# Reordering a fused attention and expert kernel: score tiles, late copies and fillers

### What is the reference?

```python
# x: (1, 256, 256), ctx: (1, 4096, 256), all float32
x = x + softmax(layernorm(x) @ ctx.T) @ ctx             # cross attention, no scale
q, k, v = split(layernorm(x) @ w_attn.T, 3)             # 16 heads of 16, causal, ALiBi bias
x = x + concat(softmax(q @ k.T / 4 + bias) @ v) @ w_proj.T
n = layernorm(x)                                        # 8 experts, 32 tokens each
top_vals, token_idx = top_k((n @ Wg.T).T, 32)           # each expert takes its 32 best tokens
g = n[token_idx]
y = (silu(g @ W1.T) * (g @ W3.T)) @ W2.T * softmax(top_vals)
x = x + scatter_add(y, token_idx)
```

### Which lines change?

ScalarE copies keys chunk i ahead of values chunk i-3. The last six score tiles run as three of block 0, then three of block 1. Eight fillers ahead of block 1's second transpose for the router go, and each router round has three in place of four. The mean of the gate weights is computed in block 0's attention. Block 1's first keys are copied by VectorE in place of ScalarE. ScalarE copies block 1's values one unit later. Block 0's projection, its addition and its statistics move later in the order; block 1's first half of the projection moves earlier, and the last unit's two heads go to two PSUM banks, copied by ScalarE and VectorE. The second half of the output is stored in two parts, the last from ScalarE's queue.

```diff
-TILES = [(i, b) for i in range(6) for b in range(TB)] + [(6, 0), (7, 0), (6, 1), (7, 1)]
+TILES = [(i, b) for i in range(NCH - 3) for b in range(TB)] + [(i, b) for b in range(TB) for i in range(NCH - 3, NCH)]
 LAST_TILE = [max(n for n, (_, b) in enumerate(TILES) if b == block) for block in range(TB)]
 WARM_BEFORE_NORM_0 = 7
-WARM_BEFORE_NORM_2 = 8
-WARM_PER_ROUND = 4
+WARM_PER_ROUND = 3
 NU0, NU1 = NG, 2 * NG
-ACT_COPIES = (1, 3, 5, 7)
+ACT_COPIES = (1, 3, 5)
...
+        def last_unit_to(s):
+            heads, _ = heads_of(1, NU1 - 1)
+            g, j = heads[s] // 4, heads[s] % 4
+            return aprobsT[:, g % 2, j, 1:3], at_bank[1][1 - s][:, 0:2 * P].rearrange("p (m q) -> p m q", m=2)
         def copies_before(n):
...
                 sync.dma_start(wup_sb[:, 4 * g:4 * g + 4], w_up[:, 4 * g:4 * g + 4]).then_inc(wup_loaded[g], 16)
-            for h in range(2):
-                sync.wait_ge(x_final, TB * (h + 1))
-                cols = slice(h * P, (h + 1) * P)
-                sync.dma_start(out[:, :, cols], x_out[:, :, cols]).then_inc(out_stored, 16)
-            sync.wait_ge(out_stored, 16 * 2)
+            sync.wait_ge(x_final, TB)
+            sync.dma_start(out[:, :, 0:P], x_out[:, :, 0:P]).then_inc(out_stored, 16)
+            sync.wait_ge(x_final, TB + 1)
+            sync.dma_start(out[:, 0, P:C], x_out[:, 0, P:C]).then_inc(out_stored, 16)
+            sync.wait_ge(out_stored, 16 * 3)
...
             shift_of(0)
-            keep_scores(LAST_TILE[0] + 1)
+            for n in range(LAST_TILE[0] + 1, LAST_TILE[1]):
+                keep_scores(n)
             lo_of(0)
...
                                         ALU.mult).then_inc(q_odd_ready, 1)
+            def keys_1():
+                dve.wait_ge(k_in_psum, 2)
+                nc.vector.tensor_copy(k_plain[:, 0, P:T], k1_ps[0]).then_inc(k_plain_ready, 1)
...
             norm_apply(1, 1, xn1_ready)
+            dve.wait_ge(wg_mean_in_psum, 1)
+            nc.vector.tensor_tensor(wg_centred[:, :, :], wg_mean_ps.unsqueeze(1).to_broadcast([P, KC, E]),
+                                    wg_sb[:, :, :], ALU.add).then_inc(wg_ready, 1)
             spread_sums(0, 0)
...
             odd_queries_1(0)
+            keys_1()
             copy_transposed(0, 3, aprobsT0_ready)
...
             spread_sums(0, 1)
-            add_projected(0)
-            dve.wait_ge(wg_mean_in_psum, 1)
-            nc.vector.tensor_tensor(wg_centred[:, :, :], wg_mean_ps.unsqueeze(1).to_broadcast([P, KC, E]),
-                                    wg_sb[:, :, :], ALU.add).then_inc(wg_ready, 1)
             bias_and_copy(6, 4)
             bias_unit(1, 7)
+            add_projected(0)
+            take_sums(0, 1)
+            normalize_y(0, 1)
+            copy_transposed(1, 6, aprobsT1_dve)
+            spread_sums(1, 1)
+            dve.wait_ge(last_head1_in_psum, 1)
+            nc.vector.tensor_copy(*last_unit_to(1)).then_inc(last_head1_ready, 1)
+            take_sums(1, 1)
             norm_of_projected(0)
-            take_sums(0, 1)
-            copy_transposed(1, 6, aprobsT1_dve)
-            normalize_y(0, 1)
-            spread_sums(1, 1)
-            take_sums(1, 1)
             normalize_y(1, 1)
...
             for i in range(3, NCH):
+                split_k(i)
                 split_v(i - 3)
-                split_k(i)
             for i in range(NCH - 3, NCH):
...
                     q_even_ready, 1)
-                scalar.wait_ge(k_in_psum, m + 2)
-                nc.scalar.activation(k_plain[:, m, P:T], k1_ps[m], ACT.Copy).then_inc(k_plain_ready, 1)
+                if m == 1:
+                    nc.scalar.activation(k_plain[:, 1, P:T], k1_ps[1], ACT.Copy).then_inc(k_plain_ready, 1)
...
                     even_queries_and_keys_1(1)
-                if n == 2:
-                    copy_v(1)
                 if n >= 1 and n - 1 in ACT_COPIES:
                     copy_transposed(n - 1)
-            copy_transposed(NU1 - 1)
+                if n == 3:
+                    copy_v(1)
+            scalar.wait_ge(last_head0_in_psum, 1)
+            nc.scalar.activation(*last_unit_to(0), ACT.Copy).then_inc(last_head0_ready, 1)
             for b in range(TB):
...
             copy_hidden(1)
+            scalar.wait_ge(x_final, 2 * TB)
+            scalar.dma_start(out[:, 1, P:C], x_out[:, 1, P:C]).then_inc(out_stored, 16)
...
             values_group(0, 0)
+            pe.wait_ge(wg_loaded, 16)
+            pe.wait_ge(centre_ready, 1)
+            pe.wait_ge(vpad_ready, 1)
+            for k in range(KC):
+                last = nc.tensor.matmul(wg_mean_ps, centre[:, :], wg_sb[:, k], start=(k == 0), stop=(k == KC - 1))
+            last.then_inc(wg_mean_in_psum, 1)
             transpose_unit(0, 2)
             values_group(1, 0)
-            sums_T(0, 0)
             pe.wait_ge(xn1_ready, 2)
             rows_T(ln1_ps, 1, xn1T_in_psum)
+            sums_T(0, 0)
             transpose_unit(0, 3)
...
             pe.wait_ge(vpad_ready, 2)
-            pe.wait_ge(wg_loaded, 16)
-            pe.wait_ge(centre_ready, 1)
-            for k in range(KC):
-                last = nc.tensor.matmul(wg_mean_ps, centre[:, :], wg_sb[:, k], start=(k == 0), stop=(k == KC - 1))
-            last.then_inc(wg_mean_in_psum, 1)
+            transpose_unit(1, 4)
             pe.wait_ge(wproj_loaded, 16)
...
                 project(o, 0)
-            transpose_unit(1, 4)
             values_group(0, 1)
...
-            pe.wait_ge(wg_ready, 1)
+            pe.wait_ge(x2_ready, 1)
             values_group(2, 1)
-            transpose_unit(1, 7)
+            def last_head_T(s, done):
+                for m in range(2):
+                    bank = at_bank[1][1 - s]
+                    last = nc.tensor.transpose(bank[:, m * P:(m + 1) * P],
+                                               aprobs[:, (NU0 + NU1 - 1) % 3, (2 * s + m) * P:(2 * s + m + 1) * P],
+                                               ident[:, :])
+                last.then_inc(done, 1)
+            def values_of_heads(js):
+                for k in range(TB):
+                    for j in js:
+                        col = UW + HD + 32 * (4 + j) - HD
+                        last = nc.tensor.matmul(y_ps[1][1][32 * j:32 * j + 32, :], vpad[:, k, col:col + 32],
+                                                aprobsT[:, 1, j, 1 + k], start=False, stop=(k == 1))
+                return last
+            pe.wait_ge(aprobs_ready, NU0 + NU1)
+            pe.wait_ge(aprobsT1_act, copies_before(5)[1])
+            last_head_T(0, last_head0_in_psum)
+            pe.wait_ge(aprobsT1_dve, copies_before(6)[0])
+            last_head_T(1, last_head1_in_psum)
             pe.wait_ge(biased_ready, NU0 + NU1)
+            project(0, 1)
             sums_T(1, 1)
-            project(0, 1)
+            values_of_heads(range(2))
+            pe.wait_ge(last_head0_ready, 1)
+            pe.wait_ge(last_head1_ready, 1)
+            values_of_heads(range(2, 4)).then_inc(y_in_psum[1], 1)
             rows_T(ln2_ps, 0, x2T_in_psum, rows=x_sb)
-            values_group(3, 1)
             project(1, 1)
...
             router_logits(0)
-            keep_warm(banks[6], WARM_BEFORE_NORM_2)
             pe.wait_ge(x2_ready, 2)
```

### What does the profiler show before the change?

How to read it: one execution, slowest core, us unless ns; L and a number is a source line. 1 busy time by engine, 2 the same in 40 slices (tenths; PEclk the granted TensorE clock), 3 DMA queues, 4 the chain that set the end, 5 groups by cost and what they waited for, 6 DMA issues and landing times.

```text
span 119.3 us, 2387 instructions
## 1 busy us (share of the span) xinstructions
PE 107.4 (90%) x903; PEld 86.4 (72%) x903; DVE 61.4 (51%) x207; ACT 66.5 (56%) x148; POOL 44.7 (37%) x51
## 2 busy tenths in 40 slices
PE   4999959997999999999999789889979797999980
PEld 4877738885899999999999566568549596334760
DVE  0778424556552435821488756994944484022131
ACT  4364799872888898534299612978830423811200
POOL 7156299999999990100000120000142703000000
PEclk9999999999999999999999999999999999999999
DMA  2999999991099840000000589898900000000003
GB/s 89 297 371 420 415 411 411 408 401 33 5 352 486 384 192 0 0 3 0 5 0 0 176 352 522 352 516 363 516 30 0 0 0 0 5 0 0 5 0 88
DMA packets 4010, 22.69 MB, mean 190 GB/s; under 512 B 544, under 2 KB 1056, under 8 KB 3616
## 3 DMA queue, kind: packets, MB, share of 16 engines
q1 hardware_dynamic: 4000, 22.55, 47.5%
HBM read 22.29 MB, written 0.26 MB: 189 GB/s over the span
## 4 chain that ended last, share of the span: by engine, by line
PE 67%; DVE 9%; DMA 7%; ACT 5%; issue 3%; POOL 2%; SPq 2%; DVEq 0%; ACTq 0%
DMA v_raw<-ctx_v 7%; PE bank L956 7%; PE bank L960 6%; PE bank L958 6%; PE bank L944 6%; PE bank L1226 6%; PE bank L886 4%; PE bank L917 4%; PE bank L1241 3%; PE bank L1015 3%; PE bank L1029 2%; POOL k_lo L401 2%; PE bank L1250 2%; PE bank L1061 2%; DVE biased L552 2%
## 5 line engine op out<-in xcount | busy, mean ns | idle before, releaser
L396 POOL TENSOR_TENSOR rstd<-vareps,power 128x1 f32<-128x1 f32 x6 | 4.2, 707 | 45.2 <-DVE vareps L456 45.2
L956 PE MATMUL bank<-v_hi,p_hi 128*128 128x258 f32 x64 | 19.5, 304 | 0.0
L504 DVE TENSOR_TENSOR p_lo<-bank,p_hi 128x512 fp32r<-128x512 f32 x16 | 11.1, 691 | 14.6 <-ACT p_hi L745 14.4
L960 PE MATMUL bank<-v_hi,p_lo 128*128 128x258 f32 x64 | 18.1, 283 | 0.0
L958 PE MATMUL bank<-v_lo,p_hi 128*128 128x256 f32 x64 | 18.0, 281 | 0.0
L406 POOL TENSOR_TENSOR v_lo<-v_raw,v_hi 128x1024 fp32r<-128x1024 f32 x8 | 17.3, 2214 | 0.0
L492 DVE TENSOR_SCALAR_CACHE_REDUCE sS<-bank 128x512 f32<-128x512 f32 x16 | 11.1, 692 | 10.4 <-PE bank L917 9.8
L401 POOL TENSOR_TENSOR k_lo<-k_raw,k_hi 128x1024 fp32r<-128x1024 f32 x6 | 14.3, 2407 | 4.8 <-ACT k_hi L704 4.8
L796 ACT ACTIVATE aprobs<-biased,nmax 128x128 f32<-128x128 f32 (+1 forms) x32 | 14.1, 445 | 3.0 <-DVE nmax L552 2.9
L738 ACT ACTIVATE sS<-sS,shift,rstd 128x512 f32<-128x512 f32 x16 | 12.4, 806 | 2.4 <-DVE shift L499 2.4
L745 ACT ACTIVATE p_hi<-bank 128x512 fp32r<-128x512 f32 x16 | 9.5, 595 | 6.9 <-PE bank L944 6.6
(11 more groups left out here) (155 smaller groups left out, 197.2 us busy)
## 6 DMA issues: line engine op xcount, KB each, us to landing
wup_sb<-w_up SPq DMA_DIRECT2D x2, 4096.0 KB, 18.2
v_raw<-ctx_v SPq DMA_DIRECT2D x8, 512.0 KB, 8.5
wdn_sb<-w_down SPq DMA_DIRECT2D x1, 4096.0 KB, 12.9
k_raw<-ctx_t SPq DMA_DIRECT2D x7, 512.0 KB, 6.8
wqkv_sb<-w_qkv SPq DMA_DIRECT2D x1, 768.0 KB, 10.5
k_raw<-ctx_t SPq DMA_DIRECT2D x2, 256.0 KB, 3.6
x_sb<-x_in SPq DMA_DIRECT2D x1, 256.0 KB, 2.7
wproj_sb<-w_proj SPq DMA_DIRECT2D x1, 256.0 KB, 10.7
```

Of the source, the lines that this page charges most:

```text
L956: nc.tensor.matmul(o_bank[b][:, 0:VC], p_hi[:, n % 2, m], v_hi[:, i, m], start=(i == 0 and m == 0), stop=False)
L960: last = nc.tensor.matmul(o_bank[b][:, 0:VC], p_lo[:, n % 2, m], v_hi[:, i, m], start=False, stop=(i == NCH - 1 and m == NT - 1))
```

### How fast was the old version?

| what | before |
|---|---|
| time, median of 3 runs | 122.11 us (121.95 to 123.99) |
| profiled execution: time, span | 121.29 us, 119.3 us |
| busy: TensorE matmul, VectorE, ScalarE, GpSimd | 90%, 51%, 56%, 37% |
| granted TensorE clock, mean | 1.0 of full speed |
| GpSimd's subtraction for one chunk of keys (L401), mean | 2,407 ns |
| exponential of one unit of block 1, two heads (L796) | about 1.0 us |
| VectorE's idle time ahead of adding block 0's projection, at 82.57 us | 1.56 us |
| shares of the chain that ended last: TensorE, VectorE, DMA, ScalarE | 67%, 9%, 7%, 5% |

### What happened to the run time?

Run time went down by 4.0%.

The changed kernel took 116.88 us (median of 4 runs, 116.26 to 117.99), the kernel before 122.03 us (4 runs). The ratio is 0.960, 95% interval 0.950 to 0.969: faster by 4.0%. The profiled execution took 116.7 us, with a span of 114.7 us against 119.3.

What follows compares the result with a forecast made beforehand. TensorE was taken to set the pace nearly throughout, so gains come only where it waits or does unneeded work. 1.3 + 0.9 + 1.4 + 0.2 = 3.8 us gave 118.3 us, range 116.8 to 120.3.

Steps and rivals of the forecast that it cites:

- The score stage: Scores of the context: waits of 1.2 us (keys chunk 3) and 0.7 us (first transpose) shrink or go; 1.3 us expected.
- the forecast new wait for the last keys: Context scores: the last keys' low half comes at about 25.1 us, where TensorE would want it at about 24.3.
- Block 1: Block 1's attention: unit 6's 0.84 us bias wait goes, last unit's copy shared, projection earlier, some returned; 0.9 us.
- statistics between two late VectorE steps: Block 1's attention: block 0's statistics, now between two late VectorE steps, return some of the gain; no separate size.
- The router: Ahead of the router: without fillers before block 1's transpose 1.6 us comes free, limited by statistics and rstd to about 1.4.
- the way to the other side: Before the router: lower TensorE clock halves fillers and first expert products, costing 6 us or more; slower by over 2%: 0.07.
- Small terms: Router rounds and output store: one filler fewer in a round and the split store give 0.2 us together.

### Why was the prediction right, and where its sizes were off?

The forecast was 118.3 us (116.8 to 120.3), faster; the kernel took 116.88 us, 4.0% less than before. The span fell by 4.60 us, the forecast's sum was 3.8.

**The main cause.** What held up TensorE went in three stages, and no later stage took any of it back: 1.2 us in the score stage (and 0.3 of earlier loads in this profile), 1.78 us in block 1's causal attention, and 1.49 us ahead of the router. The store gave 0.53 us. A lower TensorE clock in the router's rounds took 0.73 us. With only block 1's order undone, the stretch from the end of context attention to block 1's residual took 23.77 us, as before, against 21.99. Behind the score stage, from its first transpose to the end of the context attention, every profile took 36.4 to 36.5 us.

That the time lies inside the range is in part luck. Block 1 and the store gave more than forecast, and the dip of the clock, which the sum left out, took some of it away. An estimate without the dip is 116.88 less the 0.86 us by which the rounds were longer than with as many fillers at full clock: about 116.0 us, under the range's lower end.

**The score stage, forecast 1.3, measured 1.2.** The step held where the first keys landed early. The 1.2 us wait for keys chunk 3 and the 0.7 us ahead of the first transpose went, and the forecast new wait for the last keys, whose landing the change can't move, is there. It was forecast as 25.1 less 24.3 and measured 0.5 us, at 25.1. The forecast's own terms, 1.9 less 0.8, make 1.1 and not the 1.3 that it used. That copying keys ahead of values ended the 1.2 us wait is read from the profiles before and after. In the profiled execution with the stage's two orders undone the first keys landed late, and that wait doesn't occur; there the orders were worth 0.85 us, all by the order of the tiles.

**Block 1, forecast 0.9, measured 1.78.** This term was mis-sized because it looked at one wait only. The forecast took the 0.84 us for which unit 6's exponential waited for its bias. That wait did go, but VectorE then waited 1.32 us with its next copy, and unit 7's exponential waited 0.33 us for its bias. The larger part lay in ScalarE's queue: with its two moved copies put back the stretch from the end of context attention to block 1's residual took 22.99 us, so they are worth 1.00 us. ScalarE had stood idle for 0.80 us ahead of the copy of block 1's values, with exponentials behind it. The profile before showed this idle time as plainly as unit 6's:

```profile
78.67 0.39 ACT L783 ACTIVATE vpad<-bank 128x256 f32<-128x256 f32 x1 [0.80 <-PE bank L1001]
```

That statistics between two late VectorE steps give some back was right. The values' product ended at 85.38 us and the multiplication that needed it started at 85.79, behind them.

**The router, forecast 1.4, measured 1.49.** Without the fillers the transpose follows the residual at once, and the stretch to the first round falls from 4.13 to 2.64 us; with them put back it was 4.13 again.

**The clock, named as the way to the other side.** The forecast feared that without the fillers the lower clock would be granted, through the rounds and the first expert products, and would cost 6 us or more. The first half came true: in the profile the clock fell to 0.50 as the first round ended. But it was back at 1.0 at 94 us, ahead of the experts, whose stretch took 17.64 us against 17.63. The net cost was 0.73 us, because only fillers ran at half speed and only what outlasted VectorE's rounds counted. The Trainium skill (TensorE: Matmul & The Clock Gate, Part 1: The HAM clock gate) says that the clock has two levels, that recent activity of TensorE decides, and that the point of change varies between runs. The trace agrees: 0.50 and 1.00, with values between only where a stretch holds both; and in four profiles with the same router instructions the fall came from 0.4 us ahead of the first MAX8 to 0.8 us behind it. The forecast's cause, though, is not the whole. With four fillers a round and none ahead of the router the profile kept 1.0, and with block 1's order put back it kept 1.0 with three a round and none ahead. What decides whether the clock falls stays open.

**Small terms, forecast 0.2, measured 0.13 and 0.53.** One filler fewer a round is worth 0.13 us (4.32 us from MAX8 to `taken` before, 4.19 with three at full clock), but only where the clock stays up. The store gave more than was allowed for. From the last addition's start to the end of the span it took 3.04 us, and 2.51 with the last part half as large and issued from ScalarE's queue (2.51 to 2.59 in the seven profiles with the new store). Timeline of the last issues after:

```profile
112.51 0.35 SPq L372 DMA_DIRECT2D x_out_dram<-x_out  x1
112.74 0.37 ACTq L901 DMA_DIRECT2D x_out_dram<-x_out  x1
```

The last issue starts at 112.74 with the last addition done at 112.71, and takes 0.37 us; the span ends 1.6 us after it. Which of the store's parts gave the 0.53 us was not tried.

### What carries over to other kernels?

In an in-order engine, look for every instruction that idles for data while ready work stands behind it: the copy of values ahead of keys idled for 2.47 us to work for 1.06, and the copy of block 1's values ahead of exponentials for 0.80 us to work for 0.39. Follow each such wait to the next one that would bind; here the DMA of the last keys and a bias moved from unit 6 to unit 7 took back 0.5 and 0.3 us. Fillers meant to hold the clock belong where TensorE would wait anyway; placed in front of work that is ready they cost 1.5 us, more than the 0.4 to 0.9 us that the dip cost.

### What did the runs show of the hardware beyond that?

When the first keys of the context land can move the whole kernel by more than any one part of this change does. ScalarE's copy of their second half started between 5.67 and 7.46 us in eight profiles. In the three where it started at 6.98 or later, TensorE stood idle for 1.5 to 1.9 us ahead of it, and was granted 0.89 of its clock over the first 15 us. The end of the context attention came at 67.9 and 68.3 us with keys first and 69.2 without, against 64.9 to 65.4 in the four with keys first and an early start. In one of these four TensorE stood idle there for 1.1 us, and the clock stayed at 1.0. Two kernels that differ by one microsecond must therefore be compared between fixed instructions, not by their spans, and from a point behind what differed at the start: two executions with that copy at 7.46 us were already 0.46 us apart one chunk later.
